# Middle phase of a Mamba-2 block: y held with channels on partitions, and the weights' high parts rounded on ScalarE

### Which function is being tuned?

```python
proj = hidden_states @ W_in.T                     # z, xBC, dt
xBC = silu(causal_conv(xBC, conv_w) + conv_b)     # depthwise, 4 taps; gives x, B, C
dt = softplus(dt + dt_bias); A = -exp(A_log)
...
Y_diag = einsum('bclhn,bcshn,bhcls,bcshp->bclhp', C_c, B_c, Lmat, x_dt)
states = einsum('bclhn,bhcl,bclhp->bchpn', B_c, decay_states, x_dt)
...                                               # scan of the states over the chunks
Y_off = einsum('bclhn,bhcpn,bhcl->bclhp', C_c, prev_states, exp(A_cum))
y = Y_diag + Y_off + D_param * x
g = y * silu(z)
out = (g * rsqrt(mean(g * g) + EPS) * norm_w) @ W_out.T
```

### Which lines change?

- y is kept with channels on partitions: the products for the carried and the diagonal part exchange their operands, so that y comes out of TensorE transposed, and `columns` and the tile `y` are gone. The carried part is multiplied by exp(cum) along the free axis, read from a second table of rows in DRAM (`exp_rows`) that is loaded broadcast over the partitions (`load_rise`). The skip term is added in `combine`, per chunk.
- In the loop ScalarE rounds the high parts of the weights (`round_x`, `round_z`, `round_out`); GpSimd only subtracts (`low`).
- GpSimd's products for the next unit (`decay_x`, `decay_scores`) come ahead of its splitting of x.
- The convolution stays as it was.

```diff
-        y = sb("y", [P, CPB, GC])
+        carry = sb("carry", [P, 2, CT, P])
+        rise = sb("rise", [P, 2, CT, 2 * P])
...
+        exp_t = xdt[0:HEADS, :, :, :].rearrange("p c h d -> p (c h d)")
...
-        p_y = ps("p_y", [P, 2, 2, GH, HD])
+        p_y = ps("p_y", [P, 2, 2, CT, P])
...
+            def load_rise(k, gi, u, j, first=False):
+                if not first:
+                    sp.wait_ge(s_car, gi * (NB * CPB) + ((k * UNITS + u - 1) * CPB + 2 * j + 2))
+                at = u % NB * BLK + j * 2 * P
+                rows = exp_rows[k, bass.ds(gi * GH + u // NB * GH, GH), at:at + 2 * P]
+                for a in range(P // HD):
+                    sp.dma_start(rise[a * HD:(a + 1) * HD, j, :, :],
+                                 rows.rearrange("(c a) l -> a c l", a=P // HD)[a].partition_broadcast(HD)
+                                 ).then_inc(s_rise[j], 16)
...
+                sp.wait_ge(s_cumtc, k * 4 + 2)
                 sp.dma_start(cum_rows[k], cum_t).then_inc(s_stored, 16)
-                sp.wait_ge(s_stored, (k + 1) * 16)
+                sp.wait_ge(s_cumtc, k * 4 + 4)
+                sp.dma_start(exp_rows[k], exp_t).then_inc(s_stored, 16)
+                sp.wait_ge(s_stored, (k + 1) * 32)
                 for j in range(2):
                     load_cum(k, 0, 0, j, first=True)
+                for j in range(2):
+                    load_rise(k, 0, 0, j, first=True)
                 load_cum(k, 0, 1, 0)
                 with sp.Fori(1, G) as gi:
                     load_in(gi + (sx + 1), gi * GC + X0, gi * 4 + (sz + 2), gi * GC + Z0)
                     load_cum(k, gi, -1, 1)
+                    load_rise(k, gi, -1, 0)
                     load_cum(k, gi, 0, 0)
+                    load_rise(k, gi, -1, 1)
                     load_cum(k, gi, 0, 1)
+                    load_rise(k, gi, 0, 0)
                     load_out(gi + k * G, gi)
                     load_cum(k, gi, 1, 0)
+                    load_rise(k, gi, 0, 1)
                 load_cum(k, G - 1, 1, 1)
+                for j in range(2):
+                    load_rise(k, G - 1, 1, j)
...
+            def low(hi, lo, raw, rounded, n, done):
+
+                pool.wait_ge(rounded, n)
+                pool.tensor_tensor(lo, raw, hi.bitcast(F32), ALU.subtract).then_inc(done, 2)
...
-                        pool.wait_ge(s_px, V * CT + CT + ct + 1)
-                        split_x(gi + (k * (G + 1) + 2), ct)
+                        low_x(k, gi, ct)
...
-                        pool.wait_ge(s_pz, (U - b) * CT + CT + ct + 1)
-                        split_z(gi + (k * (G + 1) + 3), gi * 4 + (k * (4 * G + 2) + 6), ct)
+                        low_z(k, gi, ct)
...
-                        if ct == 0 and not (k == 0 and group0):
-                            pool.wait_ge(s_pout, U * TPB - TPB)
-                        split_out(gi + k * G, ct)
+                        low_out(k, gi, ct)
...
                 if not last:
                     this_out(1)
+                if not last:
+                    decay_x(k, gn, bn, 0)
+                    decay_scores(U + 1, bn, 0)
                 next_x(0)
                 next_x(1)
-                if not last:
-                    decay_x(k, gn, bn, 0)
                 next_z(0)
-                if not last:
-                    decay_scores(U + 1, bn, 0)
 
             def last_squares(k):
...
+            def round_x(k, gi, V, ct):
+                act.wait_ge(s_px, V * CT + CT + ct + 1)
+                act.wait_ge(s_raw_x, gi * 16 + (k * (G + 1) + 3) * 16)
+                act.activation(in_hi[:, ct, :, :], raw_x[:, :, ct * P:(ct + 1) * P], ACT.Copy).then_inc(s_round_x, 1)
+
+            def round_z(k, gi, U, ct):
+                act.wait_ge(s_pz, U * CT + CT + ct + 1)
+                act.wait_ge(s_raw_z, gi * 16 + (k * (G + 1) + 3) * 16)
+                act.activation(in_hi[:, CT + ct, :, :], raw_z[:, :, ct * P:(ct + 1) * P],
+                               ACT.Copy).then_inc(s_round_z, 1)
+
+            def round_out(k, gi, U, ct, second):
+                if ct == 0 and not second:
+                    act.wait_ge(s_pout, U * TPB - TPB)
+                act.wait_ge(s_raw_out, gi * 16 + (k * G * 16 + 16))
+                act.activation(out_hi[:, ct, :], raw_out[:, ct, :], ACT.Copy).then_inc(s_round_out, 1)
...
+                if b == 1:
+                    for ct in range(CT):
+                        round_out(k, gi, U, ct, k == 0 and second)
...
+                if b == 0 and not last_group:
+                    for ct in range(CT):
+                        round_x(k, gi, V, ct)
+                    for ct in range(CT):
+                        round_z(k, gi, U, ct)
...
-                act.activation(exp_cum[:, :, :], cum[:, :, :], ACT.Exp).then_inc(s_exps, 1)
...
+                for j, bank in enumerate((p_tr[0:HEADS, :], p_y_next[0:HEADS, :])):
+                    act.activation(exp_t[:, j * BLK:(j + 1) * BLK], bank, ACT.Exp).then_inc(s_cumtc, 1)
...
-            def gate(k, gi, b, first=False):
+            def gate(k, gi, b):
 
                 U, V = unit(k, gi, b)
+                dve.wait_ge(s_sum, U * CPB + CPB)
                 for ct in range(CT):
-                    dve.wait_ge(s_ytr, U * CT + ct + 1)
-                    dve.scalar_tensor_tensor(xs[:, b, ct, :], xs[:, b, ct, :], skip[:, bass.ds(gi * CT + ct, 1)],
-                                             p_out[:, ct, :], ALU.mult,
-                                             ALU.add).then_inc(s_skip, 1)
-                for ct in range(CT):
-                    dve.wait_ge(s_skip, U * CT + ct + 1)
                     dve.wait_ge(s_zs, U * CT + ct + 1)
                     dve.tensor_tensor(zs[:, b, ct, :], xs[:, b, ct, :], zs[:, b, ct, :], ALU.mult).then_inc(s_g, 1)
...
-                    yc = y[:, c, :].rearrange("p (h d) -> p h d", h=GH)
+                    cols = slice(c * P, (c + 1) * P)
                     dve.wait_ge(s_y2, n + 1)
-                    dve.tensor_tensor(yc, p_y[:, c % 2, 1, :, :],
-                                      exp_cum[:, b * CPB + c, heads].unsqueeze(2).broadcast_to([P, GH, HD]),
-                                      ALU.mult).then_inc(s_car, 1)
+                    if c % 2 == 0:
+                        dve.wait_ge(s_rise[c // 2], U * 32 + 32)
+                    dve.tensor_tensor(carry[:, c % 2, :, :], p_y[:, c % 2, 1, :, :],
+                                      rise[:, c // 2, :, c % 2 * P:(c % 2 + 1) * P], ALU.mult).then_inc(s_car, 1)
                     dve.wait_ge(s_st, n + 1)
                     dve.wait_ge(s_decayed, n + 1)
                     dve.tensor_tensor(state[:, :, :], p_st[:, 0:GC].rearrange("p (h d) -> p h d", h=GH),
                                       decayed[:, :, :], ALU.add).then_inc(s_state, 1)
                     dve.wait_ge(s_car, n + 1)
-                    dve.tensor_tensor(yc, p_y[:, c % 2, 0, :, :], yc, ALU.add).then_inc(s_y, 1)
+                    for ct in range(CT):
+                        done = dve.scalar_tensor_tensor(xs[:, b, ct, cols], xs[:, b, ct, cols],
+                                                        skip[:, bass.ds(gi * CT + ct, 1)], p_y[:, c % 2, 0, ct, :],
+                                                        ALU.mult, ALU.add)
+                    done.then_inc(s_y, 1)
+                    dve.wait_ge(s_y, n + 1)
+                    dve.tensor_tensor(xs[:, b, :, cols], xs[:, b, :, cols], carry[:, c % 2, :, :],
+                                      ALU.add).then_inc(s_sum, 1)
 
                 def conv(ct, steps):
                     if not last:
@@ -1415,7 +1476,7 @@
                         lns.stats(dve, k + 1, n)
 
                 if not first:
...
+                dve.wait_ge(s_stored, (k + 1) * 32)
                 times_dt(k, 0, 0, 0, first=True)
...
-                    if t >= 2:
+                    if t >= 2 or not young:
                         pe.wait_ge(s_acc, U * TPB + t - 1)
...
-                    pe.matmul(p_y[:, c % 2, 1, :, :], bc[:, 1, s:s + P], state[:, :, :], start=True, stop=True)
+                    for ct in range(CT):
+                        pe.matmul(p_y[:, c % 2, 1, ct, :], state[:, 2 * ct:2 * ct + 2, :].rearrange("p h d -> p (h d)"),
+                                  bc[:, 1, s:s + P], start=True, stop=True)
                     for h in range(GH):
-                        mm = pe.matmul(p_y[:, c % 2, 0, h, :], mix[:, c % 2, h, :], xdt[:, c, h, :], start=True, stop=True)
+                        rows_of = slice(h % 2 * HD, (h % 2 + 1) * HD)
+                        mm = pe.matmul(p_y[rows_of, c % 2, 0, h // 2, :], xdt[:, c, h, :], mix[:, c % 2, h, :],
+                                       start=True, stop=True)
                     mm.then_inc(s_y2, 1)
                     if c % 2 == 0:
                         pe.wait_ge(s_xend, U * 2 + c // 2 + 1)
                     pe.matmul(p_st[:, 0:GC], b_rows[:, b * CPB + c, :],
```

(71 more changed lines are left out.)

### What does the profiler show before the change?

How to read it: one execution, slowest core, us unless ns; L and a number is a source line. 1 busy time by engine, 2 the same in 40 slices (tenths; PEclk the granted TensorE clock), 3 DMA queues, 4 the chain that set the end, 5 groups by cost and what they waited for, 6 DMA issues and landing times. The chain is left out here.

```text
span 2827.7 us, 42716 instructions
## 1 busy us (share of the span) xinstructions
PE 2426.8 (86%) x12124; PEld 1989.4 (70%) x12124; DVE 1867.7 (66%) x3054; ACT 1266.6 (45%) x2637; POOL 1830.2 (65%) x1518
## 2 busy tenths in 40 slices
PE   6899915599999999999867999999999998589991
PEld 6787703477777777777656777777777776578771
DVE  5632244687787878777777778787877785763223
ACT  2233302455655555555425555555555554123330
POOL 5656052487787788778626778778877884466604
PEclk9999967799999999999988999999999998589996
DMA  7445251223212222222102222222222220134526
GB/s 257 146 149 156 94 144 25 56 61 81 59 59 68 76 63 59 75 65 59 39 23 64 83 59 59 67 74 66 60 70 72 59 59 23 53 139 149 157 97 197
DMA packets 180524, 242.02 MB, mean 86 GB/s; under 512 B 28620, under 2 KB 127956, under 8 KB 180440
## 3 DMA queue, kind: packets, MB, share of 16 engines
q1 hardware_dynamic: 162424, 179.04, 22.3%
q0 software_dynamic: 18016, 61.88, 7.0%
HBM read 188.72 MB, written 52.17 MB: 85 GB/s over the span
## 5 line engine op out<-in xcount | busy, mean ns | idle before, releaser
L1035 POOL TENSOR_TENSOR mamba_mix<-mamba_mix,mamba_scores 128x512 f32<-128x512 f32 x256 | 339.3, 1325 | 236.8 <-ACT mamba_mix L1199 235.7
L1567 PE MATMUL mamba_p_proj<-mamba_xt_lo,mamba_in_hi 128*128 128x512 f32 x1056 | 466.0, 441 | 22.5 <-ACT mamba_xraw L1156 22.1
L1316 DVE SCALAR_TENSOR_TENSOR mamba_xs<-mamba_xraw,mamba_taps,mamba_xs 128x512 f32<-128x512 f32 x384 | 422.2, 1100 | 33.3 <-DVE mamba_xs L1311 1.4
L1569 PE MATMUL mamba_p_proj<-mamba_xt_hi,mamba_in_lo 128*128 128x512 f32 x1056 | 416.3, 394 | 0.0
L1568 PE MATMUL mamba_p_proj<-mamba_xt_hi,mamba_in_hi 128*128 128x512 f32 x1056 | 414.3, 392 | 0.0
L1195 ACT ACTIVATE mamba_mix<-mamba_cum_l,mamba_cum_g 128x128 f32<-128x128 f32 x1024 | 324.5, 390 | 5.0 <-DMA mamba_cum_l<-mamba_cum_rows 5.0
L1350 DVE TENSOR_TENSOR mamba_total<-mamba_p_out,mamba_total 128x512 f32<-128x512 f32 x256 | 177.0, 692 | 190.7 <-PE mamba_p_out L1603 190.7
L1637 PEld LDWEIGHTS mamba_p_y<-mamba_xdt,mamba_mix 128*128 128x128 f32 x2048 | 272.8, 194 | 14.2
L1047 POOL TENSOR_TENSOR mamba_decayed<-mamba_state,mamba_exp_last_g 128x256 f32<-128x256 f32 x256 | 225.2, 880 | 75.8 <-DVE mamba_state L1398 75.8
L530 DVE TENSOR_TENSOR ffn_h<-ffn_p_gu,ffn_sil 128x256 f32<-128x256 f32 x110 | 47.0, 427 | 338.1 <-ACT ffn_sil L451 337.9
L1637 PE MATMUL mamba_p_y<-mamba_xdt,mamba_mix 128*128 128x64 f32 x2048 | 259.6, 270 | 0.0
(11 more groups left out here) (265 smaller groups left out, 5794.4 us busy)
## 6 DMA issues: line engine op xcount, KB each, us to landing
mamba_cum_l<-mamba_cum_rows SPq DMA_DIRECT2D x128, 512.0 KB, 5.1
ffn_xs<-slots_in SPq DMA_DIRECT2D x78, 256.0 KB, 2.6
slots_out<-ffn_y SPq DMA_DIRECT2D x78, 256.0 KB, 2.0
mamba_raw_x<-in_t SPq DMA_DIRECT2D x34, 512.0 KB, 7.0
mamba_raw_z<-in_t SPq DMA_DIRECT2D x32, 512.0 KB, 7.7
mamba_raw_out<-out_t SPq DMA_DIRECT2D x32, 512.0 KB, 3.7
slots_in<-ffn_xs SPq DMA_DIRECT2D x3, 3328.0 KB, 21.7
ffn_raw_in<-wg POOLq DMA_DIRECT2D x16, 512.0 KB, 4.5
```

Of the source, the lines that this page charges most:

```text
L1035: pool.tensor_tensor(mix[:, c % 2, :, :], mix[:, c % 2, :, :], scores[:, b * CPB + c, :].unsqueeze(1).broadcast_to([P, GH, P]), ALU.mult). ...
L1316: dve.scalar_tensor_tensor(dst, src[:, j:j + BLK], tap[:, 0, j:j + 1], dst, ALU.mult, ALU.add).then_inc(s_conv, 1)
L1567: pe.matmul(bank, in_hi[:, piece, kk, :], xt_lo[:, kk, c], start=(kk == 0), stop=False)
L1569: last = pe.matmul(bank, in_lo[:, piece, kk, :], xt_hi[:, kk, c], start=False, stop=(kk == KT - 1))
```

### How long did it take before?

| | before |
|---|---|
| time, median of 3 runs | 2826.67 us (2826.07 to 2828.58) |
| time of the profiled execution | 2829.79 us |
| its span | 2827.7 us |
| mean granted TensorE clock | 0.938 of full |
| busy PE / PEld | 2426.8 us (86%) / 1989.4 us (70%) |
| busy DVE / POOL / ACT | 1867.7 us (66%) / 1830.2 us (65%) / 1266.6 us (45%) |
| from 1550 to 2200 us (650 us): PE, DVE, POOL, ACT busy | 615.5, 509.9, 507.5, 371.0 us, clock 1.00 |

### What happened to the run time?

Change in run time: +1.4%.

The changed kernel takes 2868.65 us (median of 6 runs, 2867.27 to 2871.41) against 2828.28 us of the kernel before in runs beside it: a ratio of 1.0143 (95% interval 1.013 to 1.0156), so it is slower by about 40 us.

The account below looks back on a forecast made before the run. TensorE was taken to set the loop's pace, VectorE close behind. Net 1.0 us saved a slot over 64 slots, -64 us, plus 6 us for the second table gave 2769 us, range 2732 to 2815 us.

Parts of the forecast that it names:

- one sum for a whole slot: Middle phase's loop: TensorE's 1.1 - 0.2 + 0.1 = 1.0 us saved a slot, over 64 slots: -64 us.
- its waits at the start of a group, 1.03 us: TensorE's gaps at the recurrence at each group's start, 1.03 us, waiting for GpSimd's product of the decayed scores.
- The transposes' 1.1 us a slot: Eight transposes of y between output projection and next recurrence, 8 x 0.141 = 1.1 us of TensorE a slot, removed.
- VectorE's cost of 0.9 us a slot: VectorE loses 4 x 0.41 and 2 x 0.74 us, gains four times about 1.0 us: near +0.9 us a slot.
- its chain stays level: VectorE's chain from gate to combine: about 1 us a slot regained in SBUF operations was to offset its added work.
- The 1 us a slot that GpSimd's lighter load was to give back to VectorE: Three roundings, about 1.25 us a slot, go from GpSimd to ScalarE; VectorE's SBUF operations get back about 1 us.
- The order on GpSimd: The early score product was to save part of TensorE's 1.03 us wait at each group's start.
- The way to a slower kernel that the prediction named: VectorE's longer combine delays TensorE's state, GpSimd gives nothing back: +0.9 us in 64 slots, about 2855 us; slower: 0.08.
- The second table of rows: Storing and waiting for this table was to cost some 3 us a batch, +6 us.
- 0.2 us a slot: Recurrence's eight loads, 1.08 us with 64 columns moving, were to hardly grow with 128 moving: 0.2 us added a slot.

### Why was the prediction wrong?

The prediction was 2769 us, from 2732 to 2815 us, and faster; the kernel takes 2868.65 us and is slower by 40 us.

**The main cause: VectorE's combine became longer in the stretches where TensorE waits for it.** A group has a long and a short slot, 28.8 and 26.6 us before. In the part of the long slot from chunk 1's recurrence to the transposes of x, the time rose from 15.80 to 18.85 us in the full change, and to 18.80 us with the new layout of y alone, which took 2863.85 us. With the last add of combine left out, the full change took 2793.3 us, 75 us less. With the work distributed as before the change (two additions out of PSUM in combine, the skip in the gate) it took 2793.41 us, also 75 us less, and the stretch was 15.19 us. VectorE is idle for only 0.9 us of this stretch before and 0.7 us after. Combine itself takes 1.9 us more there (3.12 to 5.02 us), and the convolution and the low part of the gated values, whose tensors lie in SBUF, take 2.5 us more together; 1.2 us of copies moved out of the stretch.

**The step that failed: one sum for a whole slot.** The prediction set TensorE's saving against its costs, and VectorE's added work against what it loses, over a slot as a whole, and had TensorE set the pace, with its waits at the start of a group, 1.03 us. But before the change TensorE already waited in the long slot for VectorE, with gaps of 1.35 and 1.36 us at chunks 2 and 3. What was taken from VectorE, the skip out of PSUM, took 1.3 us a slot where VectorE has some 4 us of idle time, between the transposes of x and the next slot's chunk 1. What was given to it falls for three chunks of four between chunk 1 and the transposes of x, and this part of the slot grew, by 3.05 us in the long slot and by 0.83 us in the short one.

**The transposes' 1.1 us a slot: gone as work, but not worth 64 times that.** They stood at the slot's end. Behind the long slot the stretch from the transposes of x to chunk 1 fell from 12.79 to 10.87 us. Behind the short slot it fell only from 13.31 to 13.11 us. There GpSimd holds TensorE up: it makes the subtractions of x ahead of the scores of chunk 1, and the saved time shows as a wait of 2.36 us for these scores. With the order and the splitting as before, and the new layout, this stretch was 12.12 us, and with the subtractions of x moved earlier 10.74 us; with the transposes still in and the rounding moved it was 13.22 us.

**VectorE's cost of 0.9 us a slot, "its chain stays level".** The cost was also too small as a sum. The prediction gave the new instructions of combine 1.0 us a chunk; they take 2 x 0.337 + 0.605 = 1.28 us of VectorE in the mean, and 2 x 0.337 + 0.42 = 1.09 us where the add is not drawn out. With 1.28 us the slot's sum is 4 x 1.28 - 4 x 0.41 - 2 x 0.74 = 2.0 us, not 0.9; VectorE's busy time rose by 148 us in the whole kernel, 2.3 us for each of 64 slots.

**The 1 us a slot that GpSimd's lighter load was to give back to VectorE: it did not come.** With the rounding on ScalarE alone, on the old layout, the kernel took 2797.32 us, faster than before by 31 us, but VectorE was busy for 43.4 us a group against 43.6 us. GpSimd's instructions took 13.0 in place of 19.3 us in the short slot, and 25.3 in place of 25.1 us in the long one. In the short slot the convolution's instruction stayed at 1056 ns; in the long one it fell from 1146 to 1052 ns, but others grew, the convolution's first step from 829 to 1015 ns. In the full change the convolution's instruction rose to 1360 ns in the long slot, beside no more work of GpSimd (25.0 us), and fell to 994 ns in the short one. So the amount of GpSimd's work in a slot does not tell what VectorE pays: what counts is which of its instructions run beside VectorE's with two SBUF tensors. In the loops of the changed kernel the convolution's took 746 ns in the mean with no instruction of GpSimd beside them, and 1410 ns with one for over half of their time.

**The order on GpSimd.** The prediction expected part of the 1.03 us wait at chunk 0 back. That wait went, and one of 2.36 us at chunk 1 took its place, since x's subtractions, which wait for ScalarE's rounding, now run into the long slot. With the rounding of x ahead of the silu of x on ScalarE and its subtractions ahead of the next unit's products, the full change took 2823.88 us: 45 us less, 0.2% below the kernel before. It is a second cause beside the combine: the same order on the old layout, with the burst in it, made no kernel slower (2797.32 us). No run had both the earlier subtractions and the shorter combine, so what the two give together is open.

**The way to a slower kernel that the prediction named was the right one.** "The longer combine delays the state, with nothing given back by GpSimd" was to give 2855 us. It had the mechanism; its chance of 0.08 was too low because the relief had been assumed rather than read from the trace. That its number came near is partly luck: it had 1.8 us a group of delay less some 0.9 us of saving, and the stretches show 3.9 us (3.05 + 0.83) less 2.1 us (1.92 + 0.20).

**The second table of rows** was to cost 6 us at the two starts. The start of the first loop came 2.2 us later (530.6 against 528.4 us), and all that lies outside the loops became 4.6 us shorter: no cost that the traces show.

**The clock** was not in the sum. Behind chunk 1 of the long slot, after TensorE's wait there, the granted clock fell in 19 of 28 groups of the changed kernel, and in none of the kernel before. Two long slots of one trace, from the windows' view (length, busy times, then the clock):

```profile
1723.53:1756.01 32.48, 28.12 (x138) 21.64 (x137) 26.90 (x43) 18.58 (x37) 24.14 (x20) 0.89 0.24 65
1781.00:1812.40 31.40, 25.26 (x139) 19.34 (x138) 26.97 (x43) 18.39 (x37) 23.57 (x19) 1.00 0.30 67
```

The slot at the full level of 2.4 GHz is 31.4 us long, still 2.6 us over the 28.84 us of before. So the clock is a follow-up and not the main cause: in those 19 groups the stretch behind chunk 1 was at 1.2 GHz for a part and took 19.12 us, in the nine others 18.26 us, against 15.80 us before. By the estimate 19/28 x 0.86 us that is 0.6 us a group, or some 19 us over 32 groups. No run changed the clock by itself.

**What draws VectorE's instructions out is GpSimd beside them.** In the loops of the changed kernel combine's add took 424 to 427 ns in all 64 cases without an instruction of GpSimd beside it, and 712 ns in the mean, up to 1460 ns, where there was one for over half of its time. The contention is what the Trainium skill, page "SBUF — State Buffer", section "Who interferes with whom", describes: a VectorE instruction with two SBUF inputs contends with a GpSimd instruction that reads SBUF, and one with at most one SBUF input does not, outside the modes in which VectorE uses both of its port pairs. The traces agree: 405 to 426 ns for every PSUM-fed 128x256 operation of the state, 0.42 to 1.46 us for the add of two SBUF tensors. The page counts tensor_scalar among the operations that can enter such a mode; the convolution's first step, a tensor_scalar with one SBUF tensor, took 0.53 to 1.52 us.

### What carries over to other kernels?

A transpose on TensorE can be what lets the next engine read from PSUM: the skip's instruction took 742 ns out of PSUM and 1200 ns in the mean out of SBUF. Before a transpose is removed, count which of VectorE's instructions then have both inputs in SBUF beside a busy GpSimd, at their disturbed price and not at their best. And price savings and costs per stretch, as work that an engine loses where it was idle pays for nothing that it gets where others wait for it: cut the loop at the points where the engines meet, and ask for each piece what else ends there. Removing 1.1 us of transposes a slot, with what went with it, was worth 1.9 us in one piece and 0.2 us in the other.

### What did the runs show that was not expected?

- GpSimd's relief did not show where its work was taken away: with 6.3 us less of it in the short slot VectorE's convolution stayed at 1056 ns there, and fell from 1146 to 1052 ns in the long slot, where GpSimd had as much to do as before.
- VectorE's instructions with two SBUF tensors grew most in the long slot of the changed kernel (the convolution's from 1146 to 1360 ns), while combine's own add, the new instruction of this kind, was drawn out there at one chunk of four only.
- The diagonal part with 128 columns moving and 64 loaded took less time than with 64 moving and 128 loaded: eight loads in 0.42 us (the product behind them 0.59 us later) against 1.08 us. A chunk's step without a wait is 4.31 us against 4.39 to 4.54 us, though the carried part has four loads in place of two; the prediction had added 0.2 us a slot.
- The granted clock fell to the 1.2 GHz level after a wait of 2.36 us in one long slot, and stayed at 2.4 GHz in another that had the same wait at the same chunk (mean 0.89 and 1.00 in the two rows above).
